# Three staging buffers instead of four for the key parts of a decoder layer

### Which function is being tuned?

```python
def reference(x, ctx, mask, ...):        # x (1,1024,128), ctx (1,6404,128)
    x = layernorm(x + gated_linear_attention(x, ...))    # 4 heads
    x = layernorm(x + cross_attention(x, ctx, ctx, mask, ...))
    x = layernorm(x + mixture_of_experts(x, ...))        # 16 experts, top 4, one shared
    return x

def cross_attention(query, key, value, mask, Wq, bq, Wk, bk, Wv, bv, Wo, bo):  # H = 16, DH = 8
    q, k, v = (split_heads(t @ W + b) for each of the three)
    logits = einsum('bhqd,bhkd->bhqk', q, k) / sqrt(8) + mask * -1e9
    out = einsum('bhqk,bhkd->bhqd', softmax(logits), v)
    return merge_heads(out) @ Wo + bo
```

### What was edited?

The number of buffers of `kp` goes from four to three. Each buffer is 1,152 bf16 values wide in each partition. Chunk c uses buffer `c % KP` and waits for the store of chunk c - KP. The semaphores of the stores are counted for three buffers instead of four; nothing else differs.

```diff
 Q_PART = (0, 1, 2, 0, 1, 0)
 LOAD = 16 * 2 * 6
-KP = 4
+KP = 3
```

### What did one profiled run look like?

The page is one execution under the profiler, slowest core; times in us unless marked ns, Lnnn a source line. Parts: engine busy times, 40 slices in busy tenths (PEclk is TensorE's granted clock), DMA queues, the critical chain, the costliest instruction groups (busy, mean ns, idle before and its releaser), DMA issues.

```text
span 968.9 us, 15118 instructions
## 1 busy us (share of the span) xinstructions
PE 858.7 (89%) x6117; PEld 245.7 (25%) x6117; DVE 812.0 (84%) x965; ACT 758.7 (78%) x871; POOL 62.2 (6%) x73
## 2 busy tenths in 40 slices
PE   4874776699999999999999999999999999997896
PEld 3523774111111111111111111111111111115453
DVE  6758865499979979997997999799889979995676
ACT  2444312699999999999999999999999999991110
POOL 3935200000000000000000000000000000000000
PEclk9976587699999999999999999999999999998898
DMA  8320025350051023004201400320050020000000
GB/s 273 132 69 12 2 29 124 91 114 27 4 75 28 1 37 68 1 1 66 39 1 23 83 1 1 56 50 1 16 80 11 1 84 1 1 1 1 1 1 22
DMA packets 20689, 39.45 MB, mean 41 GB/s; under 512 B 3334, under 2 KB 17740, under 8 KB 18946
## 3 DMA queue, kind: packets, MB, share of 16 engines
q1 hardware_dynamic: 20616, 38.45, 18.2%
HBM read 31.97 MB, written 6.46 MB: 40 GB/s over the span
## 4 chain that ended last, share of the span: by engine, by line
DVE 44%; PE 24%; ACT 17%; issue 7%; DMA 3%; POOL 2%; SPq 1%; POOLq 0%; DVEq 0%
ACT prob L584 16%; PE ps L1244 9%; DVE shared L889 8%; PE ps L1232 6%; DVE epoly L899 5%; DVE epoly L898 5%; DVE epoly L897 5%; DVE epoly L896 5%; DVE state L892 3%; DVE shared L893 3%; DVE prob L752 2%; POOL shared L438 1%; POOL kbuf L434 1%; PE ps L1336 1%; DVE shared L875 1%
## 5 line engine op out<-in xcount | busy, mean ns | idle before, releaser
L584 ACT ACTIVATE prob<-ps 128x1024 f32<-128x1024 f32 x736 | 686.8, 1045 | 9.3 <-PE ps L1232 8.0
L1244 PE MATMUL ps<-prob,vaug 128*9 128x512 f32 x2944 | 385.7, 596 | 0.0
L1232 PE MATMUL ps<-qaug,kbuf 64*128 64x512 bf16 x1632 | 285.7, 386 | 33.6 <-DVE shared L889 15.4
L1232 PEld LDWEIGHTS ps<-qaug,kbuf 64*128 64x128 bf16 x1632 | 67.0, 93 | 448.6 <-ACT prob L584 383.5
L889 DVE TENSOR_SCALAR shared<-ps 128x1024 int32<-128x1024 f32 x80 | 97.9, 1224 | 15.6 <-DMA m_dram<-epoly 13.1
L899 DVE SCALAR_TENSOR_TENSOR epoly<-epoly,shared 128x1024 f32<-128x1024 f32 x80 | 98.0, 1225 | 2.8
L897 DVE SCALAR_TENSOR_TENSOR epoly<-epoly,state 128x1024 f32<-128x1024 f32 x80 | 98.0, 1225 | 2.7
L898 DVE SCALAR_TENSOR_TENSOR epoly<-epoly,state 128x1024 f32<-128x1024 f32 x80 | 98.0, 1225 | 2.7
L896 DVE SCALAR_TENSOR_TENSOR epoly<-state 128x1024 f32<-128x1024 f32 x80 | 97.5, 1218 | 0.0
L1244 PEld LDWEIGHTS ps<-prob,vaug 128*9 128x9 f32 x2944 | 43.8, 88 | 116.5 <-issue 96.8
L893 DVE TENSOR_SCALAR shared<-shared 128x1024 int32<-128x1024 int32 x80 | 55.6, 694 | 2.7
(11 more groups left out here) (213 smaller groups left out, 581.6 us busy)
## 6 DMA issues: line engine op xcount, KB each, us to landing
kbuf<-k_dram SPq DMA_DIRECT2D x96, 204.0 KB
k_dram<-shared SPq DMA_DIRECT2D x17, 288.0 KB, 2.3
kbuf<-in_c_krows SPq DMA_DIRECT2D x8, 165.8 KB
kbuf<-in_ctxT SPq DMA_DIRECT2D x1, 960.0 KB, 8.1
kbuf<-in_ctxT SPq DMA_DIRECT2D x1, 898.0 KB, 10.0
kbuf<-in_ctxT SPq DMA_DIRECT2D x1, 768.0 KB, 7.4
q_dram<-osb SPq DMA_DIRECT2D x2, 384.0 KB, 3.8
qaug<-q_dram SPq DMA_DIRECT2D x12, 64.0 KB
```

The costliest lines, as they stand in the source:

```text
L584: act.activation(prob[:, i % RING, 2 * a:2 * a + 2, :], ps[:, 2 * (n % 3):2 * (n % 3) + 2, :], ACT.Exp, scale=1.0 / LOG2).then_inc(s("act_ ...
L1232: ins = mm(ps[:, 2 * (n % 3) + i, :], kbuf[half(i), u % 2, a, t * P:t * P + P], qaug[half(i), 2 * u + a, :], start=True, stop=True)
L1244: ins = mm(ps[32 * h:32 * h + DH + 1, 6 + u % 2, :], vaug[:, t, u % NHG * HG + h, :], mine, start=first, stop=last, skip_group_check=True)
```

### How fast was the old version?

| what | us |
|---|---|
| median of 3 runs (970.66 to 973.12) | 972.59 |
| the profiled execution | 970.66 |
| its span | 968.9 |
| PE busy | 858.7 (89%) |
| DVE busy | 812.0 (84%) |
| ACT busy | 758.7 (78%) |
| POOL busy | 62.2 (6%) |

### What was predicted before the run?

The prediction took GpSimd's subtractions to set the pace of the key projection. It added 2.5 + 1 + 0.4 = 3.9 us to 972.6, giving 976.5 us, range 973.6 to 979.6.

### Did it help?

Slower: a run takes 0.65% more time than it did.

With three buffers the kernel took 977.62 us (median of 12 runs) against 970.16 us before (12 runs). The ratio of the runs is 1.0065, 95% interval 1.0043 to 1.0089, so 6.3 us slower, between 4.2 and 8.6; the two medians alone differ by 7.5. The profiled execution took 978.21 us, its span is 976.3 us.

What follows compares the result with a forecast made beforehand.

Steps and rivals of the forecast that it cites:

- the first wait: Key projection, chunk 3: L665 waits for the first store until about 26.1, moving L434 to about 26.5; 2.5 us lost.
- it reaches the end: After the key stage: everything behind starts from it, nothing makes up the delay, so the end moves by 3.9 us.
- the loop of two chunks: Key stage after chunk 3: landing, L665 and subtractions take 4.6 to 4.8 us against 4.5; near 1 us over six pairs.
- the term for late landings in the middle: Key stage: store landings above the median, hidden by four buffers, are now felt almost in full; 0.4 us more.
- The feared way to the other side: Key stage: waits separate copies from subtractions, L438 falls from near 1.4 to 0.91, saving 0.5 us per pair; time 972.5.

Runs made afterwards that it cites:

- three in turn, chunk 0 apart: Against the four-buffer kernel before (971.12 us): chunk 0 gets its own buffer, chunks 1 to 16 use three in turn; 974.56 us, ratio 1.0032.

### Why was the prediction right in sign and mechanism and short in size?

**The cause of the measured time.** The kernel is slower because VectorE must wait for the store of the key parts of three chunks ago instead of four, which puts the store's round trip to DRAM into the chain of the key stage. With four buffers kept and only the wait set to three chunks, the first matmul behind the stage began at 62.91 us; with three buffers it was 62.52, with four and the old wait 56.48. The kernel time rose by 6.3 us (4.2 to 8.6), the end of the stage moved by 6.0. Of these 2.26 us come from the first wait, 2.21 from two stores that landed late in the middle, and 1.57 from the longer loop.

**Luck in the closeness of the time.** The forecast of 976.5 us lies 1.1 below the measured 977.62, but the change was forecast at 3.9 us and measured at 6.3. The start from which it was counted, 972.6 (a median of 3 runs), lay 2.4 us above the 970.16 that 12 runs gave, and this made up for most of what the change was short of.

**Right: where the time goes and that it reaches the end.** The prediction said that everything behind the stage starts from it and nothing makes the delay up. The linear attention began 6.04 us later and the cross attention 6.2 us later (183.2 instead of 177.0). As a rule it is too strong: in a kernel with four buffers that waited at distance three in all chunks but three, the first matmul behind the stage began 2.20 us later and the cross attention at the old time, with a mean granted clock of 0.93 instead of 0.88 in the first 20 us of the way between.

**Right: the first wait, 2.5 us.** It was put on chunk 3, which must wait for the first store, issued while the input loads still run (the DMA engines were 92.5% busy from 20 to 26 us before the change). L434 of chunk 3 came 2.26 us later. With that wait alone in a kernel with four buffers, L434 of chunk 3 came 2.85 us later and the first matmul 2.32 (58.80 us).

**Nearly right: the loop of two chunks, 1 us.** It was forecast at 4.6 to 4.8 us against 4.5. Regular turns took 4.68 to 4.73 and added 1.1 us in the changed kernel; another 0.47 came once where a subtraction ran long behind a held chunk. With two buffers, where a turn serves one chunk, a chunk took 4.7 us and the kernel 1009.43 us. The parts are 2.3 for the landing, 0.37 for the cast with about 0.1 of signals on either side, and 0.96 and 0.88 for the subtractions. The Trainium skill, page "DMA: Bandwidth & Descriptors", section "Anatomy of one DMA — SWDGE (gpsimd) path", puts about 2.0 us of fixed cost on a DMA, most of it the write receipt, and fits the rest as bytes over 436 GB/s. For 288 KB that would be an estimate of 2.7 us by this page; the path here is another one, and the measured 2.3 decides.

**Wrong: the term for late landings in the middle, 0.4 us.** This is the step that failed. The prediction gave 0.4 us, without working it out, for all landings above the median together. The store of chunk 6 landed 3.9 us after its issue before the change too, and four buffers hid it: VectorE waited 1.44 us for it at chunk 10, and GpSimd lost 0.29. At distance three chunk 9 waits for it, and its whole excess over 2.3, 1.58 us, went into the stage: VectorE's cast of chunk 9 began right behind the landing. In a kernel where this store landed in 2.3 us and chunk 9 was also not made to wait for it, the subtraction of chunk 9 came 1.53 us earlier than with the wait and the late landing. The store of chunk 4 landed in 2.93 us, in 2.3 before, and brought 0.63 more. So the term is 2.21 us, and the sum is 2.26 + 2.21 + 1.57 = 6.04, where 3.9 were forecast.

**The feared way to the other side was there, and too small.** The prediction named it: waits keep VectorE's casts out of GpSimd's subtractions and these get shorter. GpSimd was busy for 33.72 us from 17 to 56 us before, and for 31.27 us from 17 to 62 us after, in the same 34 instructions, 2.45 us less. The gain is inside the loop and the landing outweighs it: a turn in which the second subtraction (L438) takes 0.88 lasts 4.70 us and one in which it takes 1.47 lasts 5.28 (both with a landing of 2.3), where the turn of before, with no landing in it, took 4.52. The Trainium skill, page "SBUF — State Buffer", section "Who interferes with whom", describes the port pair that the two share as an exclusive lock. By that rule the one that comes second waits for the whole of the other. The rows of before agree that one of the two is stretched: L438 at 43.79 took 0.91 us and the cast L668 beside it, at 43.86, 1.05; L438 at 45.71 took 1.44 and the two casts beside it, at 45.77 and 46.04, took 0.34 each. Which one came first these starts do not settle.

### What carries over to other kernels?

Before a buffer is taken out of a ring, lay the whole loop of its reuse (store issue, landing, first writer, last writer) beside the time in which the other engines get once around: here 4.7 against 4.5 us at three buffers, but 4.7 for each chunk against 2.25 at two. Then list the landings one by one and not by their median. The spare buffer was worth 1.6 us for the loop and 4.5 us at three stores that landed late. Two of them, of chunks 0 and 6, had been late before and hidden for the most part; the third, of chunk 4, became late only in the changed kernel, so a list from the trace of before shows where lateness will hurt but not every store that will be late.

### What did the runs show of the hardware that was not expected?

One store in the middle of the stage is late, at whatever time it is issued, and the lateness goes with a packet of instructions that passes while the store is under way. The store of chunk 6 landed 3.93 us after an issue at 35.56 (before), 3.88 at 38.67 (after), 3.89 at 36.81 (three in turn, chunk 0 apart) and 4.18 at 52.51 (two buffers). Each time one packet of queue 8, of 0.02 MB, passed while it was under way: from 37 to 38 us, 40 to 41, 38 to 39, and 54.5 to 54.8, so some 2 us after the issue. With the first wait alone it passed 0.8 us after the issue, and the store took 3.7. In the two kernels where that packet passed during the store of chunk 7 (41 to 42 and 38 to 39 us), the store of chunk 6 took 2.3 us and that of chunk 7 2.70 and 2.79; there the packet came within 0.5 us of the issue. With two buffers, where nothing else moves, 392 of the 400 packets of the store went as usual and 8 came up to 2 us later. So a fetch of instructions that shares the DMA engines with a store goes with a completion 0.4 to 1.9 us later.

The late store of chunk 4 in the changed kernel has a packet of instructions too, of another queue (14, 0.01 MB), which passed between 34.0 and 34.3 us, 0.7 to 0.9 after the issue. In five kernels of the experiments such a packet passed during a store that landed in 2.6 to 3.0 us. Before the change it passed from 29.3 to 29.5 us, during the store of chunk 3, which landed in 2.3 all the same; with two buffers it met no store, and none near it was late.

That the packet is the cause is read from eight traces, was not set by an experiment of its own, and has the store of chunk 3 against it as a simple rule. The 0.96 us of the packet of queue 8 do not fill the delay of 1.9, and what fills the rest is open.
